# Masked expert values of 13 tiles transposed by DMA instead of by TensorE

**Profile.** How to read it: one execution, slowest core, us unless ns; L and a number is a source line. 1 busy time by engine, 2 the same in 40 slices (tenths; PEclk the granted TensorE clock), 3 DMA queues, 4 the chain that set the end, 5 groups by cost and what they waited for, 6 DMA issues and landing times.

```text
span 1342.0 us, 26094 instructions; the slowest of 8 cores (1330.1 to 1342.0 us)
## 1 busy us (share of the span) xinstructions
PE 1274.8 (95%) x7936; PEld 758.4 (57%) x7936; DVE 801.9 (60%) x2014; ACT 575.3 (43%) x1218; POOL 251.7 (19%) x522
## 2 busy tenths in 40 slices
PE   1899999999999999999999998998899999999998
PEld 1655666566666666666666654555545455555555
DVE  4734666666666666666666667565674454545545
ACT  2544555555555555555555555555542111101110
POOL 1221212121121111112112101100002223323222
PEclk9999999999999999999999999999999999999999
DMA  9996999999999999999999868965987768687764
GB/s 246 288 171 75 134 138 130 129 144 123 147 140 132 134 133 143 132 134 138 131 147 126 134 112 137 127 106 112 169 164 155 161 135 171 157 154 125 141 126 141
DMA packets 408486, 192.65 MB, mean 144 GB/s; under 512 B 342016, under 2 KB 391936, under 8 KB 406304
## 3 DMA queue, kind: packets, MB, share of 16 engines
q1 hardware_dynamic: 358400, 117.92, 53.2%
q0 software_dynamic: 49952, 73.07, 36.4%
HBM read 121.21 MB, written 28.87 MB: 112 GB/s over the span
## 4 chain that ended last, share of the span: by engine, by line
PE 80%; DMA 9%; DVE 4%; issue 3%; ACT 2%; SPq 1%; POOL 0%; DVEq 0%; ACTq 0%; POOLq 0%
PE acc L393 29%; PE acc L382 14%; PE sc L455 14%; PE acc L430 7%; PE sc L413 7%; DMA pT<-pbig 2%; PE sc L467 2%; PE acc L491 2%; PE sc L491 2%; DMA pT<-psmall 2%; PE sc L471 2%; DMA gT<-gb 2%; ACT pbig L780 2%; DMA xst<-x 2%; DMA wqk<-wk 1%
## 5 line engine op out<-in xcount | busy, mean ns | idle before, releaser
L393 PE MATMUL acc<-xnT,wqk 128*128 128x512 bf16 x2048 | 466.2, 381 | 3.6 <-DMA wqk<-wk 3.4
L393 PEld LDWEIGHTS acc<-xnT,wqk 128*128 128x128 bf16 x2048 | 199.5, 98 | 231.9 <-issue 9.7
L780 ACT ACTIVATE pbig<-sc,nmx 128x1024 bf16<-128x1024 f32 (+7 forms) x256 | 234.8, 924 | 67.0 <-DVE nmx L612 46.8
L382 PE MATMUL acc<-wvp,xnT 128*128 128x256 bf16 x2048 | 247.9, 275 | 3.5 <-DMA xnT<-xnb 3.2
L382 PEld LDWEIGHTS acc<-wvp,xnT 128*128 128x128 bf16 x2048 | 199.7, 99 | 56.9 <-issue 15.1
L599 DVE TENSOR_REDUCE negm<-sc 128x1 f32<-128x896 f32 (+5 forms) x196 | 134.8, 688 | 158.4 <-PE sc L413 158.0
L455 PE MATMUL sc<-woT,zin 128*128 128x512 bf16 x900 | 204.0, 379 | 0.0
L413 PE MATMUL sc<-kT,qT 128*128 128x512 bf16 (+3 forms) x640 | 161.3, 348 | 15.1 <-ACT pbig L780 13.2
L455 PEld LDWEIGHTS sc<-woT,zin 128*128 128x128 bf16 x900 | 87.9, 98 | 102.5
L752 ACT ACTIVATE vs<-acc 128x256 bf16<-128x256 f32 x128 | 49.0, 383 | 218.4 <-PE acc L382 218.2
L430 PE MATMUL acc<-pT,vs 128*128 128x256 bf16 x1024 | 133.5, 273 | 8.1 <-DMA pT<-pbig 4.7
(11 more groups left out here) (89 smaller groups left out, 1233.5 us busy)
## 6 DMA issues: line engine op xcount, KB each, us to landing
xst<-x SPq DMA_DIRECT2D x15, 1024.0 KB, 16.0
out<-xt POOLq DMA_DIRECT2D x60, 256.0 KB, 4.0
xt<-x POOLq DMA_DIRECT2D x52, 256.0 KB, 11.2
woT<-wo POOLq DMA_DIRECT2D x64, 128.0 KB, 6.2
wqk<-wq POOLq DMA_DIRECT2D x60, 128.0 KB, 4.7
zd<-zs SPq DMA_DIRECT2D x120, 64.0 KB, 4.2
wvp<-wv POOLq DMA_DIRECT2D x56, 128.0 KB, 4.9
wqk<-wk POOLq DMA_DIRECT2D x56, 128.0 KB, 5.2
```

The source lines that it names most:

```text
L382: mm = pe.matmul(acc[b][:, 0:256], xnT[:, j, dc, c:c+128], wvp[pair % 2][:, dc, :], start=(dc == 0), stop=(dc == DC-1))
L393: mm = pe.matmul(acc[b][:, 0:512], wqk[:, n % 3, dc, :], xnT[:, j, dc, :], start=(dc == 0), stop=(dc == DC-1))
L780: act.activation(p_rows(seq)[:, beg:end], sc[n % 3][:, 0:end-beg], AF.Exp, bias=nmx[:, seq % 4:seq % 4 + 1], scale=-1.0, accum_out=sums[:, ...
```

**Starting point.**

| what | value |
|---|---|
| median of 3 runs | 1337.75 us |
| the profiled execution's own time / its span | 1343.59 us / 1342.0 us |
| TensorE busy (matmul) | 1274.8 us, 95% of the span |
| VectorE busy | 801.9 us, 60% |
| copy of the transposed values, L682 | x16, median 414 ns |
| DMA issue to landing, `gT<-gb`, 1060 to 1330 us | x13, median 13.4 us |
| DMA busy, `q0` / `q1`, 1060 to 1330 us | 43.7% / 23.9% of 16 engines |
| `out<-xt` stores / `xt<-x` loads, 1060 to 1330 us | x56 / x44, 256 KB each |

**Task.**

```python
# layernorm has no affine part; x: (8, 2048, 2048) float32
x = x + attn(layernorm(x), W_Q, W_K, W_V, W_O)          # causal, 16 heads of 128
g = layernorm(x)
logits = g @ Wr.T + br                                  # 8 experts
h = einsum('nd,erd->ner', g, A)                         # rank 64: 512 values per row
y = einsum('ner,eor->neo', h, B) / 64
out = x + max(softmax(logits)) * y[argmax(logits)]      # one expert per row
```

**Modification.** For tiles 0 to 12 SyncE transposes `hm` into `hmT` by DMA, issued behind the transposing transfer of `gb` for the tile two further on. The TensorE transposes and the VectorE copy of these tiles go away, and what waited for them (the next masking, the second expert product) waits for the transfer. Tiles 13 to 15 stay as they were.

```diff
@@ -41,6 +41,7 @@
 NXT = 6
 TURN = 10
 Z_OUT = 120
+NHT = 13
 
 
 def order_of(h):
@@ -240,6 +241,7 @@
         h_ev = sem("h_ev")
         ht_mm = sem("ht_mm")
         ht_ev = sem("ht_ev")
+        hT_tr = [sem("hT_tr0"), sem("hT_tr1")]
         y_mm = sem("y_mm")
         y_ev = sem("y_ev")
         out_end = sem("out_end")
@@ -461,7 +463,8 @@
                     pe.wait_ge(fa_ld, 128)
                     pe.wait_ge(s_exp, CHUNKS * NH)
                 else:
-                    pe.wait_ge(ht_ev, i)
+                    if i > NHT:
+                        pe.wait_ge(ht_ev, i - NHT)
                     pe.wait_ge(h_ev, i)
                 for dc in range(DC):
                     mm = pe.matmul(h_low, gT[:, i % 2, dc, :], faT[:, dc, 0:HA],
@@ -480,7 +483,10 @@
                 mm.then_inc(ht_mm, 1)
 
             def experts_out(i, chunks):
-                pe.wait_ge(ht_ev, i + 1)
+                if i >= NHT:
+                    pe.wait_ge(ht_ev, i - NHT + 1)
+                else:
+                    pe.wait_ge(hT_tr[i % 2], 16 * (i // 2 + 1))
                 if i == 0:
                     pe.wait_ge(fb_ld, 128)
                     pe.wait_ge(z_ev, 128)
@@ -535,7 +541,6 @@
                 out_proj(i + 2, 2)
                 experts_in(i)
                 out_proj(i + 2, 3)
-                experts_turn(i)
                 if i:
                     experts_out(i - 1, range(4))
             for dmc in range(4):
@@ -667,8 +672,10 @@
 
             def h_evac(t):
                 dve.wait_ge(h_mm, t + 1)
-                if t:
-                    dve.wait_ge(ht_mm, t)
+                if t > NHT:
+                    dve.wait_ge(ht_mm, t - NHT)
+                elif t:
+                    dve.wait_ge(hT_tr[(t - 1) % 2], 16 * ((t - 1) // 2 + 1))
                 dve.wait_ge(dve_own, own[0])
                 dve.tensor_tensor(hm[:].rearrange("p (a e) r -> p a e r", a=2),
                                   h_both.rearrange("p a (e r) -> p a e r", e=NE // 2),
@@ -676,9 +683,8 @@
                                       [128, 2, NE // 2, RK]), op=ALU.mult).then_inc(h_ev, 1)
 
             def ht_evac(t):
-                dve.wait_ge(ht_mm, t + 1)
-                if t >= 2:
-                    dve.wait_ge(y_mm, 4 * t - 4)
+                dve.wait_ge(ht_mm, t - NHT + 1)
+                dve.wait_ge(y_mm, 4 * t - 4)
                 dve.tensor_copy(hmT[:, t % 2], sc[2][:, 512:768].bitcast(BF16).rearrange(
                     "p (c e) -> p c e", c=4)).then_inc(ht_ev, 1)
 
@@ -717,7 +723,6 @@
                 o_evac(t + 2, 3)
                 g_stats(t + 2, 3)
                 g_moments(t + 2)
-                ht_evac(t)
                 if t:
                     for dmc in range(4):
                         y_evac(t - 1, dmc)
@@ -1070,6 +1075,12 @@
                     for q in range(4):
                         xt_load(2, q)
 
+            def h_turn(t):
+                sp.wait_ge(h_ev, t + 1)
+                if t >= 2:
+                    sp.wait_ge(y_mm, 4 * t - 4)
+                sp.dma_start_transpose(hmT[:, t % 2], hm[:].rearrange("p e r -> p (e r)")).then_inc(hT_tr[t % 2], 16)
+
             def g_turn(t):
                 sp.wait_ge(g_app, t + 1)
                 if t == 0:
@@ -1096,6 +1107,8 @@
                     late_loads(seq // 16, seq % 16)
             for t in range(NT):
                 g_turn(t)
+                if t >= 2 and t - 2 < NHT:
+                    h_turn(t - 2)
                 if t < 2:
                     for q in range(4):
                         load_fb(4 * t + q)
```

**Estimate beforehand.** The prediction took TensorE's pace of 21.03 us a turn as overtaken by a single-buffer loop of 21.9 to 23.4 us. About 12 turns lose 11 to 28 us; 12 us on 1337.75 us gave 1350 us, range 1336 to 1371.

**Outcome.** Change in run time: +2.8%.

The changed kernel takes 1375.99 us in the median of 5 runs, against 1337.75 us before: a ratio of 1.0283, 95% interval 1.0255 to 1.0312. That is 38 us slower. (Disturbed runs, in which the four cores of one die have a lower clock, 0.82 to 0.84 in the run of 1560.12 us, come with the kernel before as well; they count in this median of all runs, but not in the ratio.) The profiled execution took 1372.74 us, and its slowest core, core 6, 1371.2 us.

The account below looks back on a forecast made before the run.

Parts of the forecast that it names:

- What the change removes: Gap before the expert product with four TensorE transposes: 0.23 us in each of 13 turns, at most 3.0 us freed.
- The loop: Masking through both transpositions to next masking, closed by the single buffer: 21.9 to 23.4 us a turn against 21.03 us.
- the sum: Loss from the single-buffer loop: 0.9 to 2.4 us in each of about 12 turns, 11 to 28 us in all.
- from the loop to the time of the kernel: Whole kernel: of 11 to 28 us lost, shorter landings give some back; 12 us taken, forecast 1350 us.
- TensorE's own wait for the late transfer: Before the expert product: small transposition lands at 1165.3 to 1166.8, wanted at 1165.1; alone about even.
- The other side: Small transfer slips through while the large one waits, lands by 1162: 1335 us; chance of faster by over 0.2% 0.11.

**Why the direction was right and the size wrong.**

**The main cause: the place of the small transfer in SyncE's order.** The transposition of the masked values of tile t is issued behind the large transposition of tile t+2, which waits for a residual add, the layernorm and ScalarE. With the small one issued ahead of the large one, two lines swapped and nothing else, the same 13 transfers landed in 3.8 us in the median on the slowest core instead of about 12, the waits were gone, the kernel took 1338.2 us against 1339.8 us before, and no core's mean clock was below 0.990. The transposition by DMA costs nothing that could be measured there; its late issue costs 38 us.

**What the change removes: right, and small.** It was put at 0.23 us a turn, 3.0 us in all, and VectorE's copy at nothing. With that swap a turn takes 20.8 us instead of 21.03. The gain itself (ratio 0.9981, 0.9957 to 1.0005) is no more than the spread.

**The loop: right in its parts.** The forecast was that one buffer for the masked values closes a loop: masking, residual add, layernorm, large transposition, small one, next masking, of 21.9 to 23.4 us a turn (0.9 to 2.4 us lost in each of about 12 turns), with the small transfer landing 15.2 to 16.7 us after the issue of the large one. On core 6, the slowest of the profiled execution, the six landings on the chain took 16.2, 16.6, 16.2, 17.9, 13.8 and 19.9 us, 16.8 on average. Over eight turns the maskings of the eight cores lie 178 to 189 us apart, where they lay 168 us apart before: 1.2 to 2.7 us a turn, 2.1 on average, against the 0.9 to 2.4 forecast. The six cores with a mean clock of 0.989 or more ended 11 to 28 us later than the same core before, and 11 to 28 us was the sum. That this agrees so well is partly luck: these spans also hold short stretches at a lower clock, which the sum had not. On core 1, 24.7 us later, the granted clock was 0.70, 0.74 and 0.83 in three stretches of 10 us (from 1120, 1210 and 1260 us on).

**The step that failed: from the loop to the time of the kernel.** The prediction took 12 us, from the low end of its sum, on the ground that turns with a short landing give some back. They hardly did: single turns of 19.3 to 20.5 us occur, but 2.1 us a turn was lost on average, which is 25 us over 12 turns. A late turn delays the next large transposition too, and TensorE, busy 20.8 us a turn, has little slack to catch up with. The time is also that of the slowest of eight cores, while the sum used one landing for all. And TensorE's own wait for the late transfer was called about even, so that the single buffer alone would cost. It was not even: with two buffers for the masked values, where VectorE no longer waits, the kernel still took 1367.14 us (ratio 1.0214), and the small transfer landed 20.2 and 23.7 us after the issue of the large one in two cases on the slowest core, where 15.2 to 16.7 us had been forecast. The eight cores ended at 1337.8 to 1368.1 us on the same program: TensorE's waits for the transfer were 8.9 us in all on one core and 27.7 us on another. That spread was nowhere in the sum.

**What the prediction left out: TensorE's clock.** It stood in the sum at nothing. On core 6 of the profiled execution the turns up to 1212 us cost 138.0 us from the expert product of tile 1 to that of tile 7, against 126.2 us on the profiled core before: 11.8 us lost in waits. From there to the end it took 159.2 us against 134.6 us: 24.6 us more, with no wait for the transfer in the chain, at a granted clock of 0.50 for about 6 us, 1.00 for some 4 us and then 0.81. So on this core most of the loss stood in the clock. In the three runs of the changed kernel that were compared, the slowest core without such a fall (mean clock 0.985 or more) ended at 1360.9, 1361.9 and 1365.9 us, the slowest with it at 1371.2, 1374.4 and 1382.4 us. As an estimate from these spans, the fall put 10 to 17 us on the kernel, if the cores that fell would not have ended last anyway; without it the time would lie near the upper end of the sum and inside the range that was forecast. With more work a core came close to the measured time without the fall: with eight useless matmuls put ahead of the wait in each of 12 tiles (21 us in all), one with a mean clock of 0.989 ended at 1374.1 us, after turns of 24.7 us on average against the 22.2 to 23.7 us of the changed kernel.

Two things have to be kept apart here. The half clock after a pause is shown: the kernel before, with one pause of 5.48 us in a single tile, took 8.6 us more, and the expert product after the pause ran 3.62 us instead of 1.89. The Trainium skill, "TensorE: Matmul & The Clock Gate", section "What's actually happening", says that the array's clock is gated down when it has been idle and released by activity; the 0.50 after the pause of core 6 and the 1.00 a few us later agree. The lasting 0.81 on a pair of cores is not explained. It came in each of those three runs of the changed kernel, each time on at least one pair of neighbouring cores (mean clocks 0.958 to 0.973 there). In the runs compared it did not come (no mean clock below 0.982) with the small transfer issued first, with one or four pauses in the kernel before, with two buffers, or with the pauses filled by 16 useless matmuls a turn, and it came in one of four runs with 8. So the late transfer and TensorE's pauses are each not enough for it, and what it takes is not shown. Nor is a lower clock the changed kernel's alone: in two of 13 runs of the kernel before, the four cores of one die had mean clocks of 0.90 to 0.94. Whether the fall of a pair is the same thing is open. The same page of the Trainium skill, section "Seeing it yourself", states a peak-current limit that takes a whole die to 13/16 of the clock, 81.2%, once three of its four cores run dense matmuls. The level fits the 0.81. The condition does not: in the profiled execution before the change all eight cores worked at 0.992 or more, and here cores 6 and 7 fell while cores 4 and 5 of the same die kept 0.995 and 0.990. Why those pairs fell stays open.

**The other side.** That the small transfer slips through and lands by the next masking, with 1335 us, did not happen in the order that was written. It is about what happened when it was issued first (1338.2 us).

**What to carry to other kernels.**

Before a wait on an engine is replaced by a transfer, look for what stands ahead of that transfer in its issuing engine's order, and when that is ready: here a transposition that was ready at once was put behind one that waits for nearly half a turn of work (11.2 us of a turn of 24.5 from the masked values written to the issue), and two swapped lines were worth 38 us. A transfer that reads a single buffer ties the writer of that buffer to its landing; go round the loop and compare the sum with the turn, but forecast the slowest core and not the average one, and ask also what the consumer of the transfer waits. A pause of TensorE can cost more than its length: after the one of 5.48 us the work started at half the clock, and the kernel took 8.6 us more.

**What was unexpected of the hardware.**

- A pair of neighbouring cores can go from a granted clock of 1.00 to 0.81 in the middle of a kernel and stay there for the remaining 150 us, while the other six cores of the chip come back to 1.00 after each short fall (the profiled execution of the changed kernel).
- The landing time of a small transposing transfer (4 blocks of 128 x 128) depended strongly on when it was issued: 2.3 us at best and 3.8 us in the median (one core) when issued soon after masking, 12.2 us in the median behind a transfer of 16 blocks on the same queue; its issue on SyncE took up to 7.56 us there and up to 1.85 us when it went first.
- Between cores that run the same program, TensorE's waits for these transfers differed by a factor of three (8.9 and 27.7 us with two buffers).
